# Splitting the input transfers of the first chunk over two DMA queues, in a one-core vision-transformer block

## The edit

The partitions of every transfer into `first` are cut in two halves, 0 to 63 on SP's queue and 64 to 127 on ACT's, and the waits count both. On ACT's queue the two slices of block 0 stand ahead of `columns_sb` and blocks 1 and 2 behind it, ahead of the bias. `keep_busy` runs four products of ones and not five; the transpose stays ahead of the last one.

```diff
-    KEEP_BUSY = 5
+    KEEP_BUSY = 4
...
             for ih in range(KC):
-                sp.dma_start(first[:, 0, ih], first_in[0, :, ih]).then_inc(first_half_in[ih], 16)
+                sp.dma_start(first[0:64, 0, ih], first_in[0, 0:64, ih]).then_inc(first_half_in[ih], 16)
             for c in range(1, C):
-                sp.dma_start(first[:, c], first_in[c]).then_inc(first_in_sem[c - 1], 16)
+                sp.dma_start(first[0:64, c], first_in[c, 0:64]).then_inc(first_in_sem[c - 1], 16)
...
-                    pe.wait_ge(first_half_in[ih], 16)
+                    pe.wait_ge(first_half_in[ih], 32)
...
-                pe.wait_ge(first_in_sem[c - 1], 16)
+                pe.wait_ge(first_in_sem[c - 1], 32)
...
         def _(act):
+            for ih in range(KC):
+                act.dma_start(first[64:128, 0, ih], first_in[0, 64:128, ih]).then_inc(first_half_in[ih], 16)
             act.dma_start(columns_sb[:], columns_in).then_inc(columns_in_sem, 16)
+            for c in range(1, C):
+                act.dma_start(first[64:128, c], first_in[c, 64:128]).then_inc(first_in_sem[c - 1], 16)
             act.wait_ge(bias_step, 1)
```

## What the kernel has to compute

```python
patches = _patchify(x, PATCH)                      # 32 x 36 x 768
tokens = jnp.einsum('bnd,ed->bne', patches, W) + b  # E = 256
out = jnp.concatenate([cls, tokens], axis=1) + pos_embedding   # 32 x 37 x 256
...
h = tok(x, ...)
h = layernorm(h + attention(h, ...))
h = layernorm(h + feed_forward(h, ...))
```

## Where the time went without the edit

| what | us |
|---|---|
| median of three runs | 144.91 |
| the three runs | 144.91, 144.40, 145.32 |
| time of the profiled execution | 144.98 |
| its span in the profile | 143.3 |
| TensorE busy with products | 136.4 (95% of the span) |
| VectorE, ScalarE, GpSimd busy | 72.8, 55.9, 45.3 |
| mean granted TensorE clock | 0.998 |

### Profiler output for the unedited kernel

One profiled execution on the slowest core, in us unless ns is written; L12 is line 12 of the kernel. 1 busy time (PEld: TensorE's weight loads), 2 busy tenths in 40 slices (PEclk: granted clock), 3 DMA queues, 4 the chain that ended last, 5 costly groups with the idle time before them and its releaser, 6 DMA issues.

```text
span 143.3 us, 2707 instructions
## 1 busy us (share of the span) xinstructions
PE 136.4 (95%) x1026; PEld 109.4 (76%) x1026; DVE 72.8 (51%) x147; ACT 55.9 (39%) x115; POOL 45.3 (32%) x126
## 2 busy tenths in 40 slices
PE   6999999999999999999999999999999999999960
PEld 6677777877657796678887787887888888888850
DVE  4201312582994997759850578630999103520241
ACT  3000221634343759704549602747205442545000
POOL 6210301123046502662480135660055502520022
PEclk9999999999999999999999999999999999999999
DMA  4999999200000000000010001100001100020011
GB/s 136 362 387 409 323 432 425 117 0 0 5 0 2 5 2 2 0 14 0 0 41 0 0 0 41 37 0 0 0 5 37 37 0 5 2 74 0 0 37 37
DMA packets 4387, 10.64 MB, mean 74 GB/s; under 512 B 631, under 2 KB 1943, under 8 KB 3863
## 3 DMA queue, kind: packets, MB, share of 16 engines
q1 hardware_dynamic: 4224, 10.43, 19.4%
q10 hardware_dynamic: 150, 0.05, 0.2%
HBM read 9.26 MB, written 1.21 MB: 73 GB/s over the span
## 4 chain that ended last, share of the span: by engine, by line
PE 82%; DVE 9%; DMA 4%; issue 2%; ACT 1%; SPq 1%; POOLq 0%; POOL 0%; DVEq 0%; ACTq 0%
PE bank_s L559 23%; PE bank_z L589 15%; PE bank_z L437 5%; PE bank_w L589 5%; DMA first<-in_first 4%; PE bank_p L454 4%; PE bank_o L437 4%; PE bank_p L455 3%; DVE recip L892 3%; PE bank_s L484 3%; PE bank_o L532 2%; PE bank_o L533 2%; PE bank_s L543 2%; PE bank_w L437 2%; PE bank_p L501 2%
## 5 line engine op out<-in xcount | busy, mean ns | idle before, releaser
L559 PE MATMUL bank_s<-hnT,w 128*128 128x256 f32 (+1 forms) x160 | 33.1, 365 | 0.0
L559 PEld LDWEIGHTS bank_s<-hnT,w 128*128 128x128 f32 x160 | 28.5, 190 | 3.8 <-ACT hnT L771 0.4
L589 PE MATMUL bank_z<-w,act 128*128 128x256 f32 x112 | 26.3, 380 | 0.0
L589 PEld LDWEIGHTS bank_z<-w,act 128*128 128x128 f32 x112 | 20.9, 190 | 2.7
L761 ACT ACTIVATE act<-bank_s,columns_sb 128x256 f32<-128x256 f32 (+1 forms) x40 | 16.2, 455 | 15.8 <-PE bank_s L559 15.8
L771 ACT ACTIVATE hnT<-bank_s,columns_sb 128x128 f32<-128x128 f32 (+1 forms) x20 | 7.8, 446 | 26.4 <-PE bank_s L543 26.4
L333 POOL TENSOR_TENSOR rstd<-var,exponents 128x3 f32<-128x3 f32 (+1 forms) x10 | 8.8, 883 | 22.9 <-DVE var L905 22.8
L892 DVE RECIPROCAL recip<-bank_p 128x222 f32<-128x222 f32 (+1 forms) x6 | 8.8, 1466 | 7.7 <-PE bank_p L509 7.7
L353 POOL TENSOR_TENSOR fvar<-fmv,quarter_eps 128x1 f32<-128x1 f32 (+1 forms) x10 | 1.9, 191 | 33.1 <-DVE fmv L934 33.1
L885 DVE TENSOR_TENSOR probs<-probs,allowed 111x888 f32<-111x888 f32 (+1 forms) x11 | 11.6, 1096 | 0.6 <-ACT probs L752 0.6
L320 POOL TENSOR_TENSOR signs<-signs 111x8 f32<-111x8 f32 (+1 forms) x11 | 3.0, 273 | 26.9 <-ACT signs L723 26.9
(11 more groups left out here) (114 smaller groups left out, 213.5 us busy)
## 6 DMA issues: line engine op xcount, KB each, us to landing
xT<-in_patches SPq DMA_DIRECT2D x9, 288.0 KB, 7.2
q<-in_fc_q SPq DMA_DIRECT2D x2, 1024.0 KB, 12.6
s<-in_fc_scales SPq DMA_DIRECT2D x2, 1024.0 KB, 14.6
out<-fin SPq DMA_DIRECT2D x9, 128.0 KB, 1.7
first<-in_first SPq DMA_DIRECT2D x2, 544.0 KB, 6.0
first<-in_first SPq DMA_DIRECT2D x2, 272.0 KB, 3.0
wvp<-in_wvp SPq DMA_DIRECT2D x1, 296.0 KB, 7.4
wo<-in_wo SPq DMA_DIRECT2D x1, 256.0 KB, 7.9
```

What stands on the lines that cost most here:

```text
L559: last = mm(block[:, i], w1[:, e, f * 128:(f + 1) * 128], hnT[p % 2][:, e, 0:n], start=(e == 0), stop=(e == E2 - 1))
L589: last = mm(z_bank(b)[0:w, 0:D], act2[:, f, in_pair(b)], w2[:, f, :], start=(f == 0), stop=(f == FB - 1))
```

## Timing with the edit

The edit cost 3.9% of the run time.

| kernel | median us | runs | profiled span |
|---|---|---|---|
| before | 145.07 | 144.40 to 145.32 | 143.3 |
| changed | 150.82 | 150.53 to 151.13 | 149.4 |

Four runs of each kernel stand behind these numbers. The ratio is 1.0391, with a 95% interval of 1.0363 to 1.0419: 3.9% slower. The profiled execution of the changed kernel took 151.13 us. Its span is 6.1 us longer, and all of that is there before chunk 1 begins.

The account below looks back on a forecast made before the run. The prediction took block 1's transfer of `first`, in the first 7.3 us, to bound the start. Block 1 landing 0.3 us earlier was the whole sum, 144.91 to 144.6 us, with a range of 143.8 to 145.6.

Parts of the forecast that it names:

- its rival at 146.3: Block 1's eight products: a gap behind four warm-ups delays TensorE's speeding-up, 0.17 us each, 1.4 us; no chance of its own.
- Block 1 is what TensorE waits for, and what it gains or loses moves the end one for one: Start of L427 at 7.30 us: hangs on block 1's transfer; weight load idle 0.57 us, block 1 expected 0.3 us earlier.
- The split moves no byte fewer and shares the same engines, and two queues fill them sooner: Transfers into `first`: same 16 engines, filled sooner by two queues; block 1 lands 0.3 us earlier, half a microsecond of doubt.
- Block 1's second half is issued some 0.3 us later: ACT's queue: block 1's second half stands fourth, some 0.3 us later than before, at 0.4 us an issue.
- The fifth warm-up brings little while its first slice lands after 3.7 us: Before block 0: removing about 0.4 us of warm-up helps only if the first slice lands before about 3.7 us.
- `columns_sb` and the bias land one or two microseconds later, with several to spare: Loads of the columns and bias: one or two microseconds later, several to spare, nothing added to the sum.

Follow-up runs that it names:

- the gaps filled: Changed kernel with extra products of the tile of ones ahead of block 0's two slices and block 1, in TensorE's gaps; 148.91 us, ratio 1.0255.

## Review

### Why the prediction was wrong

It forecast 144.6 us, within 143.8 to 145.6. It was 150.82 us, beyond even its rival at 146.3.

**The main cause.** Cutting the transfers to 64 partitions lowers what the DMA engines move to 217 to 244 GB/s, from 340 to 390, and with two queues block 1's half on ACT's queue has only a share of that low rate, so that it is in 3.25 us later (10.51 instead of 7.26 us). TensorE waits, and its products stay slow for longer: 2.90 us in the profiled execution. The parts alone cost much less. Four kernels, all with four warm-ups, show it:

| kernel | one queue | two queues |
|---|---|---|
| whole 128-partition transfers | 145.51 us, ratio 1.0025 | 145.82 us, ratio 1.0056 |
| halves of 64 partitions | 146.64 us, ratio 1.0115 | 150.82 us, ratio 1.0391; measured again 148.93 us, ratio 1.0251 |

Each ratio is to the kernel before, measured beside it. With the halves all on one queue the rate was as low, 235 to 250 GB/s, but block 1 landed at 8.34 us. With two queues and whole transfers the rate was 346 to 399 GB/s.

**Why both together are worse than the parts.** On one queue, block 1 stands ahead of everything that isn't needed yet. On two, ACT's half of it is issued at 2.92 us behind three issues of 0.56, 0.85 and 0.62 us, and then shares the engines with SP's queue, which still has its half of block 2 and, from 3.29 us on, patches of later chunks: 52% of the engines' time for ACT's and 51% for SP's queue between 9 and 11 us. With 128-partition transfers ACT's issue comes at 1.73 us and block 1 is complete at about 7.6: against those, 1.2 us of the 2.9 us between 7.6 and 10.5 are the later issue, and 1.7 us the slower transfer. This is a comparison of two traces; how much of these 1.7 us is the sharing and how much the low rate wasn't isolated, nor was the order on ACT's queue changed.

The Trainium skill says this of such a split. "DMA: Bandwidth & Descriptors", section "Rules for kernel authors", advises against two transfers to disjoint partition halves, as both halves run on all 16 engines, and for one transfer of 128 partitions. The runs agree with the advice, and show more than a split that brings nothing: even on one queue the halves took 1.0115 times the kernel before, where the missing warm-up alone gave 1.0025. The same page, section "Queues, rings and completion order", has each engine take turns between the queues that have work for it; the two shares of 52% and 51% agree.

**Step by step.**

- *Block 1 is what TensorE waits for, and what it gains or loses moves the end one for one*: right in the first half only. Block 1 was 3.25 us late and chunk 1 started 6.15 us later, the 6.1 us of the span, so a late block 1 cost nearly two for one. There was also less to gain than the 0.57 us for which the weight load waited: the products themselves were idle for only 0.11 us between 6 and 8 us.
- *The split moves no byte fewer and shares the same engines, and two queues fill them sooner*: no byte fewer is right, but not what followed. The prediction took the times of whole transfers, 3.0 us for 272 KB and 6.0 us for 544 KB, and let the halves move at the same rate. This is the step that failed. No row of the kernel before showed a 64-partition transfer into `first`, and the term had the wrong sign: 0.3 us earlier was forecast, 3.25 us later came.
- *Block 1's second half is issued some 0.3 us later*: it was issued at 2.92 us, 1.2 us later than 1.70. An issue was priced at 0.4 us, and the three ahead of it took 0.56 and 0.85 us for the halves of block 0 and 0.62 us for the columns.
- *The fifth warm-up brings little while its first slice lands after 3.7 us*: right. Taken out alone, it gave 145.51 us, ratio 1.0025 with 0.9996 to 1.0054, and the slice was in at 3.86 us, so block 0 started at 3.90 us and not earlier.
- The rival, a late speeding-up of TensorE's products, was a real term, but mis-sized and tied to the wrong condition. It was priced at 0.17 us for each of eight products, 1.4 us, where its own pairs of 1.0 and 0.5 us make 0.25 each, and block 2's eight products were left out; and it was held against one warm-up less. It measured 2.90 us in the first trace and 1.56 us in the second trace of the same kernel (5.71 us for the four groups against 4.15), on top of the late data. A forecast that let the data be late should have added it.
- *`columns_sb` and the bias land one or two microseconds later, with several to spare*: the spare was right, the delay was not. The columns were first used at 8.84 us and not at 3.92, the bias at 12.4 and not at 5.8, and no product waited for either. But the issue of the columns stands in the chain, with 0.62 us ahead of block 1's.

The Trainium skill, page "TensorE: Matmul & The Clock Gate", section "Part 1: The HAM clock gate (the "warmup" mystery)", says that TensorE starts at 1.2 GHz, that activity releases it to 2.4 GHz, and that the point of change differs from run to run. The traces agree with the first, 0.96 and 0.49 us a pair, and fit the second: the products were fast from about 9.5 us with the gaps filled, and from over 13 us without. On the third they differ in size: the page gives plus or minus 500 ns from run to run, and here two traces of one kernel changed at about 13.6 and 16.6 us. The measurement decides.

**What stays open.** Why 64 partitions lower the rate was not tried, as by another choice of 64 partitions; size and row length are not the reason, as 272 KB in rows of 2176 bytes on 128 partitions kept the full rate, and a half of 272 KB with rows of 4352 bytes did not. That idle gaps put off the speeding-up rests on one pair of traces and on the order of the others, with no gain in time.

### What to carry to other kernels

Keep all 128 partitions in each piece, and if a transfer must be split, split it along its free dimension: here that kept 346 to 399 GB/s where halves by partitions got 217 to 250, though it saved nothing either (145.82 us against 145.51 with four warm-ups on one queue). A second queue added no bandwidth to engines that were already busy, and put what was wanted now in competition with what the first queue had fetched ahead, so count for each queue the bytes ahead of the last piece that is waited for. Where TensorE is still in its slow stretch, late data cost twice here, once as a wait and once as slow products behind it, and the second term moves by microseconds between runs.

### What the runs showed of the hardware that was not expected

- Issuing a transfer of 64 partitions took longer than issuing one of twice the size: 0.54 to 0.64 us on SP's queue and 0.47 to 0.85 us on ACT's, against 0.38 to 0.45 us for 128 partitions of the same tile. Partitions are not all of it: the columns, 128 partitions, took 0.62 us between the halves and 0.41 us in the kernel before.
- The low rate reaches other transfers in flight. Between 9 and 11 us of the changed kernel SP's queue moved mostly whole 128-partition blocks of patches, 0.21 MB in 95 packets with 50.9% of the engines' time; before, the same kind of block went at 0.80 MB in 387 packets with 102.4%. That is 0.41 MB instead of 0.78 MB for each whole share of the engines. Between 10 and 11 us alone, with SP's halves of `first` all in, it was 0.11 MB with 50.2% against 0.41 MB with 103.8%.
- The same kernel measured 1.0391 (1.0363 to 1.0419) the first time and 1.0251 (1.0170 to 1.0332) the second, intervals that don't meet. The runs were 150.53 to 151.13 us the first time and 147.87 to 150.70 us the second. The two traces put the moment when TensorE's products become fast about 3 us apart.
